# Routing stage of a mixture-of-experts layer: logits in the norm's block, shared experts' products on VectorE, one-hots by eights

## What was changed

The 32 logit matmuls move from the routing block into the norm's block, each group of four behind the transposes of the group after it, into a PSUM tensor that now outlives that block. ScalarE does the exponentials before the first gate instead of after the second. The products of the shared experts and the additions into X leave GpSimd for VectorE, which reads the up projection and the down projection directly from PSUM (ScalarE's copies of both are gone); they are set between the steps of the chain by `shared(count)`, 18 of them ahead of the one-hots and one in each of the first 14 groups of those. The one-hots are made eight pairs at a time in two operations; the token number, which was multiplied in on VectorE, is now a scale in two ScalarE operations a group (`number`), behind the gate of the unit. `invert(g)` does eight matmuls and stands behind `up(u)` from unit 19 on; three groups are left over after the last unit. The counts move from unit 10 to 9, the owners from 15 to 13.

```diff
-def normalise_all(nc, C, sems, tag, src, dst, turned=None, affine=None, beside=None):
+def normalise_all(nc, C, sems, tag, src, dst, turned=None, affine=None, beside=None, logits=None):
...
                     mm.then_inc(t_mm, 1)
+                    if logits is not None and g > 0:
+                        logits(pe, t_done, g - 1)
+                if logits is not None:
+                    logits(pe, t_done, NB // 4 - 1)
         sems.clear()
...
-def sort_and_share(nc, C, sems, tag, X, XN, XT, wr, bias, wg, wu, wd, W, experts, k, blocks, rows, weights, idx, sel, share,
+def sort_and_share(nc, C, sems, tag, X, XN, XT, L, bias, wg, wu, wd, W, experts, k, blocks, rows, weights, idx, sel, share,
                    inv, owner):
...
         ids = sb("ids", [P, NB])
...
         G, U = [ps("G0"), ps("G1")], [ps("U0"), ps("U1")]
...
         flat = lambda a: a[:, :, :].rearrange("p b e -> p (b e)")
...
                     chain.add(f(*args))
-                chain.add(nc.vector.tensor_scalar(ids[:, :], C.steps, C.rank[:, 0:1], None, ALU.add))
-                dve.wait_ge(l_mm, 1)
+                emitted = [0]
+
+                def shared(count):
+                    for u in range(emitted[0], min(emitted[0] + count, units)):
+                        wait(dve, silu_done, u + 1)
+                        wait(dve, y_mm, u - 1)
+                        nc.vector.tensor_tensor(h[:, u % 2, :], sg[:, u % 2, :], U[u % 2][:, :], ALU.mult).then_inc(h_done, 1)
+                        emitted[0] = u + 1
+                        if u >= 5 and u % 4 == 1:
+                            add(u // 4 - 1)
+
+                def add(g):
+                    wait(dve, y_mm, 4 * g + 4)
+                    part = X[:, g * 512:(g + 1) * 512]
+                    nc.vector.tensor_tensor(part, part, Y[:, :], ALU.add).then_inc(x_done, 1)
+
+                def one_hots(g):
+                    wait(dve, id_done, g - 1)
+                    wait(dve, inv_mm, g - 1)
+                    own = slice(8 * g, 8 * g + 8)
+                    nc.vector.tensor_tensor(at_row[:, g % 2, :, :], bcast_in(lo[:, own], P), bcast_mid(C.iota[:, 0:P], 8),
+                                            ALU.is_equal).then_inc(row_done, 1)
+                    nc.vector.tensor_tensor(at_block[:, g % 2, :, :], bcast_in(hi[:, own], blocks), bcast_mid(C.iota[:, 0:blocks], 8),
+                                            ALU.is_equal).then_inc(block_done, 1)
                 for i in range(2):
...
                 at["shifted"] = chain.steps
+                chain.add(nc.vector.tensor_scalar(ids[:, :], C.steps, C.rank[:, 0:1], None, ALU.add))
+                shared(1)
                 chain.wait()
...
                 chain.add(nc.vector.tensor_reduce(mx[:, :], s[:, :, :], AXX, ALU.add))
+                shared(1)
                 step(nc.vector.reciprocal, mx[:, :], mx[:, :])
                 step(nc.vector.tensor_tensor, s[:, :, :], s[:, :, :], bcast_in(mx[:, :], experts), ALU.mult)
+                shared(1)
                 chain.wait()
...
                     chain.add(nc.vector.max(top[:, b, :], s[:, b, :]))
+                shared(1)
                 chain.wait()
...
                 chain.add(nc.vector.tensor_tensor(share, s[:, :, :], kth, ALU.is_gt))
+                shared(1)
                 chain.wait()
...
                 chain.add(nc.vector.tensor_tensor_scan(flat(cum), ends_mask[:, :], flat(eq), 0.0, ALU.mult, ALU.add))
+                shared(1)
                 step(nc.vector.tensor_scalar, left[:, :], left[:, :], -1.0, float(k), ALU.mult, ALU.add)
                 step(nc.vector.tensor_tensor, cum[:, :, :], cum[:, :, :], bcast_in(left[:, :], experts), ALU.is_le)
+                shared(1)
                 step(nc.vector.tensor_tensor, flat(eq), flat(eq), flat(cum), ALU.mult)
...
                 at["chosen"] = chain.steps
+                shared(2)
                 step(nc.vector.tensor_tensor, share, sel, s[:, :, :], ALU.mult)
+                shared(1)
                 dve.wait_ge(count_mm, 1)
...
                 at["counted"] = chain.steps
+                shared(1)
                 step(nc.vector.tensor_tensor_scan, flat(run), ends_mask[:, :], flat(by_tile), 0.0, ALU.mult, ALU.add)
+                shared(1)
                 step(nc.vector.tensor_tensor, eq[:, :, :], bcast_in(run[:, :, NB - 1], NB), bcast_mid(C.steps, experts), ALU.is_gt)
                 step(nc.vector.tensor_reduce, held[:, :], eq[:, :, :], AXX, ALU.add)
+                shared(1)
                 step(nc.vector.tensor_tensor_scan, ends[:, :], ends_mask[:, 0:experts], held[:, :], 0.0, ALU.mult, ALU.add)
...
                 at["owned"] = chain.steps
+                shared(1)
                 step(nc.vector.tensor_scalar, first[:, :], first[:, :], float(P), 0.0, ALU.mult, ALU.add)
                 step(nc.vector.tensor_tensor, flat(run), flat(run), flat(by_tile), ALU.subtract)
+                shared(1)
                 step(nc.vector.tensor_tensor, run[:, :, :], run[:, :, :], bcast_in(first[:, :], NB), ALU.add)
...
                 step(nc.vector.tensor_tensor, cum[:, :, :], by_token(run), L[:, :].rearrange("p (b e) -> p b e", e=experts), ALU.add)
+                shared(1)
                 step(nc.vector.tensor_tensor, cum[:, :, :], cum[:, :, :], sel, ALU.mult)
+                shared(1)
                 chain.wait()
...
                     chain.add(nc.vector.max(top[:, b, :], cum[:, b, :]))
+                shared(1)
                 chain.wait()
+                chain.add(nc.vector.tensor_scalar(whole[:, 0, :, :], top[:, :, 0:k], -1.0, 0.0, ALU.add, ALU.add))
+                step(nc.vector.tensor_scalar, whole[:, 1, :, :], whole[:, 0, :, :], 7, None, ALU.arith_shift_right)
+                chain.add(nc.vector.tensor_scalar(whole[:, 2, :, :], whole[:, 0, :, :], 127, None, ALU.bitwise_and))
+                chain.wait()
+                chain.add(nc.vector.tensor_copy(lo[:, :], whole[:, 2, :, :].rearrange("p b i -> p (b i)")))
+                chain.add(nc.vector.tensor_copy(hi[:, :], whole[:, 1, :, :].rearrange("p b i -> p (b i)")))
+                chain.wait()
+                for g in range(NB * k // 8):
+                    one_hots(g)
+                    shared(1)
+                add(units // 4 - 1)
                 chain.add(nc.vector.tensor_scalar(idx[:, :, :], top[:, :, 0:k].rearrange("p b i -> p i b"), -1.0, 0.0, ALU.add, ALU.add))
-                places = idx[:, :, :].rearrange("p i b -> p (i b)")
-                step(nc.vector.tensor_scalar, whole[:, 0, :], places, 7, None, ALU.arith_shift_right)
-                chain.add(nc.vector.tensor_scalar(whole[:, 1, :], places, 127, None, ALU.bitwise_and))
-                chain.wait()
-                chain.add(nc.vector.tensor_copy(lo[:, :], whole[:, 1, :]))
-                chain.add(nc.vector.tensor_copy(hi[:, :], whole[:, 0, :]))
-                chain.wait()
-                for t in range(k * NB):
-                    wait(dve, inv_mm, t - 7)
-                    nc.vector.tensor_scalar(at_row[:, t % 8, :], C.iota[:, 0:P], lo[:, t:t + 1], None, ALU.is_equal).then_inc(row_done, 1)
-                    nc.vector.tensor_scalar(at_block[:, t % 8, :], C.iota[:, 0:blocks], hi[:, t:t + 1], ids[:, t % NB:t % NB + 1],
-                                            ALU.is_equal, ALU.mult).then_inc(block_done, 1)
-                dve.wait_ge(owner_mm, 1)
-                dve.wait_ge(inv_mm, k * NB)
+                dve.wait_ge(inv_mm, NB * k // 8)
                 chain.add(nc.vector.tensor_copy(owner[:, :], O[0:1, 0:2 * P]))
...
                     wait(pe, silu_done, u - 1)
-                    wait(pe, up_done, u - 1)
+                    wait(pe, h_done, u - 1)
                     rhs = XT[:, (u // 4) * 512:(u // 4 + 1) * 512]
...
                     wait(pe, h_done, u + 1)
-                    wait(pe, yc_done, u // 4)
+                    wait(pe, x_done, u // 4)
                     for c in range(4):
...
-                def invert(t):
-                    pe.wait_ge(row_done, t + 1)
-                    pe.wait_ge(block_done, t + 1)
-                    nc.tensor.matmul(O[:, 256:256 + blocks], at_row[:, t % 8, :], at_block[:, t % 8, :],
-                                     start=(t == 0), stop=(t == k * NB - 1), skip_group_check=True).then_inc(inv_mm, 1)
-
-                for b in range(NB):
-                    mm = nc.tensor.matmul(L[:, b * experts:(b + 1) * experts], tile_of(XT, b), wr, start=True, stop=True)
-                mm.then_inc(l_mm, 1)
-                per = k * NB // (units // 2)
+                def invert(g):
+                    pe.wait_ge(id_done, g + 1)
+                    pe.wait_ge(block_done, g + 1)
+                    for c in range(8):
+                        mm = nc.tensor.matmul(O[:, 256:256 + blocks], at_id[:, g % 2, c, :], at_block[:, g % 2, c, :],
+                                              start=(g == 0 and c == 0), stop=(g == NB * k // 8 - 1 and c == 7),
```

(82 more changed lines are left out.)

## The computation

```python
x = x + _L2_ffn_ref(_layernorm(x), ...)

def _L2_ffn_ref(x, router_w, router_bias, gate_w, up_w, down_w, sgate_w, sup_w, sdown_w):
    flat = x.reshape(B * T, D)                       # 4096 x 128
    logits = flat @ router_w.T + router_bias         # 32 experts
    scores = jax.nn.softmax(logits, axis=-1)
    topk_scores, topk_idx = jax.lax.top_k(scores, 4)
    ...                                              # the chosen experts, in the stage's last block
    out = out + jax.nn.silu(flat @ sgate_w.T) * (flat @ sup_w.T) @ sdown_w.T
```

## The kernel as it stood

| | |
|---|---|
| time, median of 3 runs | 4341.05 us (4336.73 to 4345.51) |
| the profiled execution | 4299.48 us, span 4297.7 us |
| mean granted TensorE clock | 0.897 of full |
| VectorE, TensorE busy in 2525 to 2597 us (72 us) | 44.44 us, 63.71 us |
| VectorE, TensorE busy in 2597 to 2684 us (87 us) | 80.59 us, 79.50 us |
| granted clock in 2500 to 2525, 2525 to 2597, 2597 to 2684 us | 0.56, 0.88, 0.98 |
| first operation of the chain | 2538.3 us |
| end of the chain's last maxima (L3148) | 2594.5 us |
| end of the block's last operation (L3263, GpSimd) | 2683.3 us |

### Its profile

One profiled execution on the slowest core, in us unless ns is written; L12 is line 12 of the kernel. 1 busy time (PEld: TensorE's weight loads), 2 busy tenths in 40 slices (PEclk: granted clock), 3 DMA queues, 4 the chain that ended last, 5 costly groups with the idle time before them and its releaser, 6 DMA issues. The chain is left out here.

```text
span 4297.7 us, 90968 instructions
## 1 busy us (share of the span) xinstructions
PE 3425.4 (80%) x29719; PEld 2570.0 (60%) x29719; DVE 2674.6 (62%) x5732; ACT 2440.6 (57%) x9638; POOL 2180.9 (51%) x2597
## 2 busy tenths in 40 slices
PE   7969969968879899993598978786999846497266
PEld 4646635557768678882465646555888724265266
DVE  5857759956657566666787859334666436587212
ACT  5959834534424377772237942454878736397154
POOL 3534349959944333332364523774666328453443
PEclk8979989989989899997798979998999968698588
DMA  7013310010000000000000030342000023300076
GB/s 97 2 24 53 41 28 1 1 50 1 1 32 2 3 6 5 5 4 4 4 3 14 10 106 1 89 92 36 19 21 19 8 94 130 49 2 2 29 265 243
DMA packets 325692, 171.19 MB, mean 40 GB/s; under 512 B 213080, under 2 KB 301415, under 8 KB 323989
## 3 DMA queue, kind: packets, MB, share of 16 engines
q1 hardware_dynamic: 311718, 138.68, 12.4%
q0 software_dynamic: 13568, 27.36, 2.9%
HBM read 131.36 MB, written 37.23 MB: 39 GB/s over the span
## 5 line engine op out<-in xcount | busy, mean ns | idle before, releaser
L2067 POOL TENSOR_TENSOR l1x_Sx<-l1x_Sx,l1x_sm 128x512 f32<-128x512 f32 x128 | 133.3, 1041 | 288.7 <-DVE l1x_sm L2242 288.7
L2067 POOL TENSOR_TENSOR l3a_Sx<-l3a_Sx,l3a_sm 128x512 f32<-128x512 f32 x128 | 133.5, 1043 | 169.3 <-DVE l3a_sm L2242 167.7
L2326 ACT ACTIVATE l1x_Sx<-l1x_Sx,l1x_nmx 128x128 f32<-128x128 f32 x512 | 199.3, 394 | 33.5 <-DVE l1x_nmx L2236 33.5
L2326 ACT ACTIVATE l3a_Sx<-l3a_Sx,l3a_nmx 128x128 f32<-128x128 f32 x512 | 199.4, 396 | 32.9 <-DVE l3a_nmx L2236 32.7
L1062 PEld LDWEIGHTS l0f_acc<-l0f_d_xk,l0f_d_Z 128*128 128x128 f32 x1024 | 124.7, 191 | 114.2 <-POOL l0f_d_Z L1030 113.2
L3306 POOL DMA_INDIRECT l2f_b_xb<-l2f_tokens,l2f_inv x160 | 162.3, 1014 | 59.2 <-issue 49.9
L509 ACT ACTIVATE l2x_Pr<-l2x_S,l2x_nmx 128x128 f32<-128x128 f32 x512 | 183.9, 424 | 0.5 <-DVE l2x_nmx L445 0.5
L946 ACT ACTIVATE l0x_Pr<-l0x_S,l0x_nmx 128x128 f32<-128x128 f32 x512 | 181.4, 403 | 3.5 <-DVE l0x_nmx L863 2.6
L509 ACT ACTIVATE l3f_Pr<-l3f_S,l3f_nmx 128x128 f32<-128x128 f32 x512 | 182.8, 408 | 0.1
L509 ACT ACTIVATE l0a_Pr<-l0a_S,l0a_nmx 128x128 f32<-128x128 f32 x512 | 182.4, 403 | 0.5 <-DVE l0a_nmx L445 0.5
L1345 POOL TENSOR_TENSOR l0f_c_Z<-l0f_c_Z,l0f_c_shiftT 128x1024 f32<-128x1024 f32 x64 | 149.3, 2364 | 51.4 <-ACT l0f_c_shiftT L1283 51.4
(11 more groups left out here) (712 smaller groups left out, 12020.5 us busy)
## 6 DMA issues: line engine op xcount, KB each, us to landing
l3f_b_W<-in_l3f_we SPq DMA_DIRECT2D x72, 514.0 KB, 5.8
l3x_Mb<-l3x_dram_max SPq DMA_DIRECT2D x32, 512.0 KB, 4.3
l2f_results<-l2f_b_ys SPq DMA_DIRECT2D x40, 256.0 KB
l2f_W<-in_l2f_w SPq DMA_DIRECT2D x1, 6144.0 KB
l3f_sorted<-l3f_blank SPq DMA_DIRECT2D x1, 4680.0 KB
l3f_b_xb<-l3f_sorted SPq DMA_DIRECT2D x18, 260.0 KB, 5.7
l0f_ew<-in_l0f_ew SPq DMA_DIRECT2D x1, 4096.0 KB
l3f_o_y<-l3f_results SPq DMA_DIRECT2D x8, 512.0 KB
```

What stands on the lines that cost most here:

```text
L2067: pool.tensor_tensor(quad(Sx, s, q), quad(Sx, s, q), bcast_in(sm[:, s, 4 * q:4 * q + 4], P), ALU.mult).then_inc(w_done, 1)
L2326: ins = nc.scalar.activation(Sx[:, s, h, :], Sx[:, s, h, :], ACT.Exp, bias=nmx[:, s, h:h + 1], accum_out=sm[:, s, h:h + 1])
```

## Forecast, written ahead of the run

The prediction took VectorE's chain to bound the routing block's first half and TensorE its second. Logits -2.5 us, chain +4 us and second half +8 us gave about +10 us, so 4351 us, range 4333 to 4362 us.

## Measured

The edit cost 0.54% of the run time.

| | before | after |
|---|---|---|
| time, median of 9 runs | 4341.05 us (4331.22 to 4349.60) | 4363.77 us (4355.69 to 4371.62) |
| ratio to before, 95% interval | | 1.0054 (1.0044 to 1.0065) |
| span of the profiled execution | 4297.7 us | 4360.5 us |
| first step of the chain to the end of its last maxima | 56.2 us | 65.4 us |
| from there to the inverted places | 85.8 us | 109.0 us |

The change costs 0.54%, 23 us. The two profiled spans differ by 63 us, and 31.5 us of that lie in the gather block, whose code is the same. Of the other 31 us, 27.5 us are the stretch from the norm's start to the first gather, and some 4 us lie behind the gather block, where the code is the same as well.

The account below looks back on a forecast made before the run.

Parts of the forecast that it names:

- the sum: Whole change: -2.5 us for the logits, +4 us in the chain, +8 us in the second half, about +10 us.
- the second half: Routing block's TensorE-bound part: inverting matmuls wait for Silu and scaling, 97 us where it was 88.8, +8 us.
- the chain: VectorE chain, routing block's first half: +13.8 new work, +10 gate waits, -14 old waits, -6 faster operations, +4 us.
- The logits among the norm's transposes: Logit matmuls, 13.4 us before the chain: TensorE's cost nearly stays, one wait and idle slots go, 2 to 3 us saved.
- six operations: VectorE chain: operations overlapping GpSimd's products take 2.17 us instead of 1.22 us; with GpSimd idle about six return 6 us.
- 17 products and 3 additions: VectorE chain: the work of 512 columns VectorE takes over, estimated at 0.69 us each, 13.8 us.
- VectorE's in-order queue waits 10 us for the gates: VectorE chain: its queue now waits for gates (Silu behind the second table load, counts, short steps), put at 10 us.
- the two terms: VectorE chain: about 6 us given back with GpSimd idle, against 13.8 us for 17 products and 3 additions.
- Twelve turns of 6.7 us: Second half: inverting matmuls start 1.7 us after the Silu starts, a turn grows from 4.79 to 6.7 us, twelve take 80 us.
- 17 us around them: Second half: estimate for the lead-in and three left-over groups, beside twelve turns of 80 us, 17 us.
- Not slower only if the scaling overlaps TensorE's work: Routing block: chain's waits near 3 us instead of 10, scaling mostly overlaps, second half keeps 88.8 us; time 4335 us.

## Review

### Why the prediction named the right cause and too small a time

The prediction was slower by 10 us, 4351 us, with 4333 to 4362 us as its range. Measured were 4363.8 us, 23 us slower and just outside. The main cause is one that it named. From unit 19 on ScalarE's queue has the unit's Silu first and then the scaling of a group's one-hots, and TensorE's queue has the inverting matmuls directly behind the up projection. So up projection, Silu, scaling and inverting matmuls run one after another, and TensorE idles 1.9 us in each of 13 turns, 24.8 us in all. With the two calls on ScalarE swapped and all else as changed, the kernel took 4341.6 us, level with the kernel before (0.9995, 0.9985 to 1.0004). By the ratios that is 25.6 us (with both intervals some 19 to 32 us), the whole loss as far as the runs tell.

What failed are two terms of the sum, both too small. The larger miss is the second half: +8 us was forecast and +20.2 us measured (109.0 us where it was 88.8 us). The smaller is the chain: +4 us was forecast and +9.2 us measured (65.4 us where it was 56.2 us). With the 1.9 us of the logits the trace adds up to +27.5 us, where the sum had about +10 us.

Point by point:

- *The logits among the norm's transposes save 2 to 3 us, since TensorE's work stays and only a wait and idle slots go.* Right in kind, and a little high: the first step of the chain came 1.9 us sooner after the norm's start (35.4 us where it was 37.3 us; a second trace of the kernel before had 36.7 us). Moved alone, the logits gave no difference in time that the runs resolve (1.0004, interval 0.9991 to 1.0016).
- *VectorE gets back about 6 us from six operations because GpSimd is idle, and pays 13.8 us for 17 products and 3 additions.* Right in kind. Adding the picks (`l2f_sel`) took 1.23 us instead of 2.17 us, three operations of the same size shrank alike, and a small one took 0.17 us instead of 1.06 us: 4.7 us in these five. The 20 new operations took 0.68 us each, 13.6 us, and overlapped their neighbours a little. VectorE's busy time in the chain went from 41.3 to 47.8 us, 6.5 us more where the two terms have 7.8 us. The Trainium skill (SBUF — State Buffer, SBUF: two separate sides) says that a VectorE operation with two SBUF inputs and a GpSimd operation that reads SBUF cannot share a port pair: whichever starts first holds it for its whole instruction. The trace agrees in that adding the picks took 0.94 us longer while GpSimd multiplied.
- *VectorE's in-order queue waits 10 us for the gates, the chain grows by 4 us.* This is the chain's term that was mis-sized. VectorE waited 17.1 us for Silus, and the chain grew by 9.2 us. What the sum lacked was the other direction: TensorE waits for VectorE's addition before it can write the down projection's bank. The addition stood behind a reduction, a scan and a product; TensorE idled 4.6 us, then ran at a granted clock of 0.50, and VectorE waited 4.9 us for the gate that came of it. With the additions one unit earlier VectorE's waits for Silus were 9.9 us and the chain took 59.2 us, 3 us more than before: without these waits the forecast would have held.
- *Twelve turns of 6.7 us and 17 us around them, 97 us where it was 88.8 us.* The mechanism was right, both sizes were low. To the block's last operation it was 109.0 us. Twelve turns took 85.1 us instead of 80 us: eleven of 6.95 us, because the two scalings take 1.32 us and not 1.1 us, and one of 8.61 us, in which the matmuls behind the 1.9 us wait ran at a granted clock of 0.68. The 17 us for lead-in and left-over groups, which had no row behind them, were 23.9 us. Of these, 11.5 us passed from the maxima to the first inverting matmul, with a wait of 3.1 us for the fourth addition and TensorE at half clock behind it. The other 12.4 us are mostly work: four groups of inverting matmuls and the last down projections, with TensorE idle for 0.7 us, and two casts. With the swap on ScalarE the end took 12.2 us.
- *Not slower only if the scaling overlaps TensorE's work.* That is what the swap does, and then the change is level with the kernel before. With the additions a unit earlier as well it is faster, 4331.1 us (0.9965, 0.9952 to 0.9979).

So with both places in the queues mended the restructuring is worth some 15 us (9 to 21 us), and the two places together took 38 us away (1.0054 less 0.9965). In the order in which they were mended, the order on ScalarE has 25.6 us of that and the place of the additions 13 us; in the other order it would be 34 and 4 us. In the trace with both mended the gain lies behind the maxima, 74.1 us where it was 85.8 us, while the chain is still 3 us longer. Which part of the restructuring brings it was not run, except for the logits, which alone gave nothing that the runs resolve.

### What to carry to other kernels

Where two engines run in step, write down for one turn what each queue's next instruction waits for: work whose input is ready (here the scaling, whose one-hots lay ready 1.8 us before it began) belongs ahead of work that must wait for this turn's matmuls. Work that is moved into another engine's dependent chain is priced by its duration and by everything that waits for it: a 0.7 us addition that frees a PSUM bank cost TensorE 4.6 us because it stood behind 3.5 us of reduction and scan and a product. And before a difference of two profiles is laid to a change, each block should be held against a second profile of the same kernel.

### What the runs showed of the hardware

TensorE's clock fell to its lower level, 1.2 GHz (a granted clock of 0.50), after short waits inside a busy stretch, but not after each. Stretches of the changed kernel (start:end length, busy of PE, PEld, DVE, ACT, POOL, granted clock, DMA share, GB/s):

```profile
2554.30:2558.80 4.50, 0.00 (x0) 0.00 (x0) 4.50 (x5) 0.60 (x1) 0.00 (x0) 0.83 1.06 372
2559.00:2564.00 5.00, 5.00 (x12) 3.04 (x13) 1.05 (x1) 0.00 (x0) 0.00 (x0) 0.50 0.55 194
2565.00:2570.00 5.00, 5.00 (x25) 3.09 (x24) 3.56 (x4) 1.09 (x2) 0.00 (x0) 1.00 0.01 3
...
2602.70:2607.50 4.80, 4.80 (x12) 3.18 (x13) 3.35 (x6) 0.00 (x0) 0.00 (x0) 0.50 0.00 2
```

and one of the run with the swap, behind the same addition:

```profile
2602.70:2607.50 4.80, 4.02 (x22) 2.85 (x23) 4.63 (x10) 1.13 (x3) 0.00 (x0) 1.00 0.01 2
```

Both kernels waited 3.11 us for the fourth addition; one went on at 0.50 of the clock and one at 1.00. A wait of this size thus costs its own length, and sometimes some 5 us of half speed more, which here was 2.8 us of time. Even the 1.9 us waits did it now and then: in the changed kernel one of the 13 was followed by 4.1 us at a granted clock of 0.68, in which 16 inverting matmuls took 3.36 us instead of 2.44 us, and in the run with only the additions moved the first was followed by 4.1 us at 0.58. The Trainium skill (TensorE: Matmul & The Clock Gate, HAM oscillation — how this bites in real kernels) describes the same of a kernel whose matmuls wait for DMA between bursts and restart at the half rate; the trace agrees behind the 4.6 us wait for the first addition, with VectorE in the DMA's place.

ScalarE took 0.71 us for a scaling of 128 x 512 with a scale per partition, and 0.60 us for a Silu of the same size without one. The Trainium skill (ScalarE: Activation LUTs, What ACT_TABLE_LOAD costs) says that each per-partition operand adds about 93 ns; the trace agrees, with 0.11 us between the two, though here the Silu also reads PSUM and the scaling SBUF. The forecast had priced the scaling at the Silu's row.
